# Moving a first pair's third score, its normalisations and its mask reads inside a software-pipelined attention, and FFN's first and last operands

## The chip, the cores and the metric

The kernel runs on one core of a Trainium2 chip. The metric is the device time of one execution in microseconds (us); the profile of one execution shows what each engine did in it. The engines are TensorE (PE in the rows, with PEld for its weight loads), VectorE (DVE), ScalarE (ACT), GpSimd (POOL), and SyncE (SP, here only the issuer of DMAs). Data lie in HBM, in SBUF (128 partitions) or in the 8 banks of PSUM, where TensorE writes.

## The reference, cut to what matters

384 nodes with 1024 features, a graph layer with 16 heads, and a feed-forward layer (FFN) with ternary weights:

```python
x = x + gnn(layernorm(x))            # [384, 1024]
x = x + ffn(layernorm(x))

# gnn: q, k, v = h@wq.T + bq, ...; q2, k2, v2 = q@wiq.T + biq, ... in 16 heads of 64
mask = full((N, N), -inf).at[src, dst].set(softplus(w)[edge_type - 1])   # 12672 edges
scores = einsum('hnd,hmd->hnm', q2, k2) * scale + mask[None]
attn = softmax(scores, axis=-1)
out = einsum('hnm,hmd->hnd', attn, v2)      # then @ wo.T + bo
# ffn: 4096 wide
Wq = clip(round(W / (mean(abs(W)) + 1e-5)), -1, 1)      # for W1 and W2
out = relu(x @ Wq1.T + b1) @ Wq2 + b2
```

## The kernel before

Every engine has its own program, written out by hand in the order in which it runs; the engines meet only at semaphores (`wait_ge`), and nothing reorders work. So an engine that waits for one thing also holds back all that is written behind it.

float32 products are made in three passes of float32r matmuls: each operand is split into a high part (`w_hi`, made by ScalarE or GpSimd with a copy) and the rest (`w_lo = raw - w_hi`, made by VectorE or GpSimd), and hi*hi, hi*lo and lo*hi are summed in PSUM. The weights come as slabs of 128x1024 through three places of the tile `raw`, in which SyncE puts them one after the other.

The 16 heads are worked in 8 **pairs**, and the pairs in 11 **turns** (`stage2(i)`, i = 0 to 10, on TensorE, ScalarE and VectorE alike). In turn i

- pair i is projected to its queries and keys: `proj(i, 0..5)`, 48 matmuls, six parts; parts 0 to 2 make the queries in one bank, parts 3 to 5 the keys in another. ScalarE and VectorE take the two banks out (`project_out(i, 0)`, `project_out(i, 1)`). The weights of pairs 1 and 2 are split by ScalarE and VectorE (`split_pair`), those of pairs 3 to 7 by GpSimd (`split_slot`);
- pair p = i - 2 has its scores made: `score(p, n)` for the three node tiles n, two heads each. VectorE adds the mask and takes the row's extreme (`mask_scores(p, k)`, k = 0 to 5, L914), ScalarE takes the exponential (`exp`, L605), VectorE divides by the sum (`norm`, L921 and L923), and TensorE transposes the result (`turn(p, k)`, L1270), two to a turn's place;
- pair f = i - 3 has its last transposes and its product with the values (`pv(f, h)`).

`score(p, n)` waits until `mask_scores` has emptied the two score banks of the scores before it (`score_max >= 6p + 2n`); so `score(p + 1, 0)` needs all six `mask_scores` of pair p. Turn 2 is the first with scores (p = 0), and turn 3 the first with f = 0.

The **mask** is scattered by GpSimd with 99 indirect DMAs into six tables in HBM. SyncE reads each table back by node tile (18 reads, L361 and L364), and VectorE merges the six into `mask_n[:, n]` with five `copy_predicated` for each node tile n (`make_mask(n)`, L900): tile 0 at the end of turn 1, tiles 1 and 2 in turn 2 ahead of the scores that need them. Meanwhile ScalarE sums the magnitudes of FFN's weights (`magnitudes`, L558), slab by slab, as SyncE brings them (`stream`).

From turn 8 on the places of the projections hold the output projection with `wo` (`out_part(y, kos)`, y the six parts of node tile and half). `split_out(k)` on ScalarE and `WO_BY_POOL` on GpSimd split its slabs; slab 5 (`wo_lo[:, 2]`) is VectorE's, in turn 8. `early_sums` on VectorE empties two banks at the end of turn 8, and `out_part(2, ...)`, which opens turn 9, waits for it.

**FFN** then runs over 32 tiles of the hidden width: `signs` (ScalarE) and `ternary` (VectorE) make a tile's two ternary operands, m = 0 for the first and m = 1 for the second product; `hidden(t, u)` is the first product (16 matmuls), `relu` and `act_low` make its two halves, and `output(t, u)` is the second product, 12 pairs of 512 columns over three node tiles. The last `output` fills y_done in the order of its six parts, and each part is scaled, summed and written out; parts (0, 1) and (1, 1) go over ScalarE and GpSimd (L725, L495), the other four over VectorE (L1121).

## Time and profile before

| what | us |
|---|---|
| three runs | 513.57, 512.52, 511.08 (median 512.52) |
| the profiled execution, its own time | 512.7 |
| its span, first to last instruction | 510.7 |
| TensorE busy | 471.0 (92%) |
| VectorE, ScalarE, GpSimd busy | 347.6, 319.1, 191.9 |
| granted TensorE clock, mean over the span | 0.98 of 2.4 GHz |

The stages on the time axis of the profile: layer norm to 12 us, projections of the graph layer to 152, turns 0 and 1 to 169.4, turns 2 to 10 to about 316, the rest of the output projection and the second layer norm to 338, FFN to 500.6, the writes out behind it. TensorE's idle time inside is in three places: about 9.5 us in turn 2, 2.2 us where turn 8 meets turn 9, and some 3.7 us between the second layer norm and FFN. In a timeline row the first number is the start in us from the span's start, the second the length of the row (of several instructions, where the row ends in x2 or more); a bracket is the engine's idle time ahead of it and who ended it. Line numbers are those of the kernel before.

### The profile page before, as it was taken

Reading aid. Unit: us, or ns where it says so; the run is one execution under the profiler, and the core shown is the slowest. Engines: PE = TensorE matmul, PEld = TensorE weight load, DVE = VectorE, ACT = ScalarE, POOL = GpSimd, SP = SyncE. Lnnn points to the kernel's source line nnn. Section 1 sums busy time; section 2 is a strip of 40 time slices with the busy share of each in tenths; the row PEclk is TensorE's granted clock in tenths of the full one; section 3 lists DMA queues with packets and bytes.
Section 4 is the critical chain, followed back from the end, with each engine's and each line's share of the span. In section 5 each row is a group of like instructions: output and inputs, shape, how many; then the busy total and the mean of one; then the engine's idle time right before and its main releaser. Section 6 shows DMA issues by size and latency. Waiting matters only on the chain.

```text
span 510.7 us, 8177 instructions
## 1 busy us (share of the span) xinstructions
PE 471.0 (92%) x2611; PEld 363.8 (71%) x2611; DVE 347.6 (68%) x809; ACT 319.1 (62%) x549; POOL 191.9 (38%) x166
## 2 busy tenths in 40 slices
PE   0999899999999849999999899889999999999992
PEld 0999899998889747899888587755555555555550
DVE  4988666776626787787887877876666655565642
ACT  7525777876657236789887655166666665656551
POOL 4678777777778051464457300001011000000001
PEclk9999999999999997999999899999999999999997
DMA  7996999999984971436563702026666655656513
GB/s 282 349 389 229 401 359 372 370 383 388 325 320 155 371 285 70 191 142 246 192 226 120 248 1 87 38 59 219 217 208 203 198 210 187 216 181 221 186 38 123
DMA packets 38644, 114.94 MB, mean 225 GB/s; under 512 B 7318, under 2 KB 12252, under 8 KB 38620
## 3 DMA queue, kind: packets, MB, share of 16 engines
q1 hardware_dynamic: 35452, 114.59, 62.8%
q0 software_dynamic: 3168, 0.06, 0.5%
q8 instruction: 11, 0.18, 0.1%
q14 instruction: 13, 0.11, 0.1%
HBM read 109.41 MB, written 5.21 MB: 224 GB/s over the span
## 4 chain that ended last, share of the span: by engine, by line
PE 79%; DVE 8%; DMA 5%; ACT 3%; SPq 2%; issue 1%; POOL 0%; POOLq 0%; DVEq 0%; ACTq 0%
PE bank L1345 16%; PE bank L1378 16%; PE bank L1141 13%; PE bank L1143 12%; PE bank L1142 12%; DMA stream<-in_ffn_slabs 4%; PE bank L1287 3%; PE bank L1259 3%; PE bank L1270 3%; DVE w_lo L786 1%; DVE mask_n L900 1%; SPq L364 1%; DMA xs<-in_x 1%; DVE probs L799 1%; ACT w_hi L542 1%
## 5 line engine op out<-in xcount | busy, mean ns | idle before, releaser
L455 POOL DMA_INDIRECT mask_table<-value,cell x99 | 109.4, 1105 | 32.2 <-issue 25.2
L987 DVE SCALAR_TENSOR_TENSOR tern<-stream,thr,sgn 128x1024 f16<-128x1024 f32 x64 | 79.5, 1280 | 20.2 <-PE bank L1378 18.4
L1345 PE MATMUL bank<-h_hi,tern 128*128 128x384 f16 (+2 forms) x272 | 83.6, 317 | 2.6 <-DVE h_lo L1075 2.6
L558 ACT ACTIVATE stream<-stream 128x1024 f32<-128x1024 f32 x64 | 67.6, 1059 | 27.1 <-DMA stream<-in_ffn_slabs 26.6
L1345 PE MATMUL bank<-h_lo,tern 128*128 128x384 f16 (+2 forms) x272 | 83.6, 317 | 0.0
L585 ACT ACTIVATE sgn<-stream,thr 128x1024 f16<-128x1024 f32 x64 | 69.9, 1134 | 2.4 <-DVE thr L977 2.4
L1141 PE MATMUL bank<-hT_hi,w_hi 128*128 128x384 f32 x184 | 61.7, 335 | 1.3 <-DVE w_lo L786 1.3
L1143 PE MATMUL bank<-hT_hi,w_lo 128*128 128x384 f32 x184 | 61.5, 334 | 0.0
L1142 PE MATMUL bank<-hT_lo,w_hi 128*128 128x384 f32 x184 | 61.5, 334 | 0.0
L1378 PE MATMUL bank<-tern,act_hi 128*128 128x512 f16 x192 | 57.3, 379 | 1.1 <-DVE act_lo L1106 1.1
L709 ACT ACTIVATE act<-bank,b1s,hs 128x384 f32<-128x384 f32 x32 | 21.4, 670 | 58.1 <-PE bank L1345 58.1
L1378 PE MATMUL bank<-tern,act_lo 128*128 128x512 f16 x192 | 57.3, 379 | 0.0
L786 DVE TENSOR_TENSOR w_lo<-raw,w_hi 128x1024 fp32r<-128x1024 f32 x33 | 40.4, 1224 | 18.8 <-ACT w_hi L542 18.8
L1106 DVE TENSOR_TENSOR act_lo<-act,act_hi 128x384 f16<-128x384 f32 x32 | 23.2, 725 | 43.3 <-ACT act_hi L713 43.3
L605 ACT ACTIVATE probs<-probs,sm 128x384 f32<-128x384 f32 x48 | 29.2, 609 | 33.7 <-DVE sm L914 33.0
L1141 PE MATMUL bank<-qkv_hi,w_hi 128*128 128x384 f32 x128 | 47.2, 369 | 0.0
L542 ACT ACTIVATE w_hi<-raw 128x1024 fp32r<-128x1024 f32 x34 | 35.9, 1056 | 15.4 <-DMA raw<-in_w_slabs 8.0
L1142 PE MATMUL bank<-qkv_lo,w_hi 128*128 128x384 f32 x128 | 44.2, 346 | 0.0
L1143 PE MATMUL bank<-qkv_hi,w_lo 128*128 128x384 f32 x128 | 44.1, 345 | 0.0
L490 POOL TENSOR_TENSOR xs<-xs,b2r 128x1024 f32<-128x1024 f32 x3 | 7.1, 2360 | 97.9 <-ACT act L709 97.9
L495 POOL TENSOR_TENSOR xs<-xs,raw 128x512 f32<-128x512 f32 x2 | 2.5, 1266 | 104.7 <-ACT raw L725 104.7
L1345 PEld LDWEIGHTS bank<-h_hi,tern 128*128 128x128 f16 x272 | 26.6, 98 | 20.4 <-DVE h_lo L1075 3.0
(186 smaller groups left out, 1003.9 us busy)
## 6 DMA issues: line engine op xcount, KB each, us to landing
stream<-in_ffn_slabs SPq DMA_DIRECT2D x128, 512.0 KB, 4.3
raw<-in_w_slabs SPq DMA_DIRECT2D x56, 512.0 KB, 5.6
probs<-key_scratch SPq DMA_DIRECT2D x11, 576.0 KB
mask_table<-zeros SPq DMA_DIRECT2D x5, 576.0 KB, 8.1
mask_table<-value,cell POOLq DMA_INDIRECT x99, 5.6
xs<-in_x SPq DMA_DIRECT2D x3, 512.0 KB, 4.8
out<-xs SPq DMA_DIRECT2D x6, 256.0 KB, 2.2
hT_hi<-mask_table SPq DMA_DIRECT2D x6, 192.0 KB, 4.2
```

The source lines that it names most:

```text
L455: g.indirect_dma_start(out=tables[t], out_offset=bass.IndirectOffsetOnAxis(ap=cell[:, c:c + 1], axis=0), in_=value[:, c:c + 1], in_offset= ...
L542: a.activation(w_hi[:, s % 3], raw[:, s % 3], ACT.Copy).then_inc(w_hi_made, 1)
L558: a.activation(stream[:, g % 4], stream[:, g % 4], ACT.Abs, accum_out=gacc[:, g:g + 1]).then_inc(gamma_done, 1)
L585: a.activation(sgn[:, m, u], stream[:, 2 * m + u], ACT.Sign, bias=thr[:, m:m + 1]).then_inc(sgn_made, 1)
L605: a.activation(probs[:, k], probs[:, k], ACT.Exp, bias=sm[:, 0, k:k + 1], scale=-1.0, accum_out=sm[:, 2, k:k + 1]).then_inc(exped, 1)
L786: v.tensor_tensor(w_lo[:, s % 3], raw[:, s % 3], w_hi[:, s % 3].bitcast(F32), ALU.subtract).then_inc(w_lo_made, 1)
L987: v.scalar_tensor_tensor(out=tern[:, m, u], in0=stream[:, 2 * m + u], scalar=thr[:, m:m + 1], in1=sgn[:, m, u], op0=ALU.is_gt, op1=ALU.min ...
L1141: t_.matmul(outp, l_hi, r_hi, start=first, stop=False)
L1142: t_.matmul(outp, l_hi, r_lo, start=False, stop=False)
L1143: return t_.matmul(outp, l_lo, r_hi, start=False, stop=last)
L1345: ins = t_.matmul(bank[BANK_HID + u][:, at], tern[:, 0, u, ko * P:(ko + 1) * P], h[:, ko, at], start=(ko == 0 and part == 0), stop=(ko == ...
L1378: ins = t_.matmul(bank[BANK_Y + 2 * n + c][:], (act_hi, act_lo)[part][:, u, n * P:(n + 1) * P], tern[:, 1, u, c * 512:(c + 1) * 512], star ...
```

## The change

No computation is added or left out. What moves:

1. **Turn 1 and 2, SyncE.** The first node tile's reads of tables 0 to 3 are issued ahead of the slab for pair 2's keys, not behind it; tables 4 and 5 and the twelve other reads stay behind it.
2. **Turn 1, VectorE.** `project_out(1, 1)` and `split_pair(1, 1)` leave the end of turn 1 (its function returns after `make_mask(0)`) and stand in turn 2 behind `mask_scores(0, 0)` and `(0, 1)`.
3. **Turn 2.** TensorE runs `score(0, 2)` behind `proj(2, 5)`, not between parts 3 and 4. VectorE runs `norm(0, 2)` and `(0, 3)` ahead of `make_mask(2)`, not behind `mask_scores(0, 5)`. ScalarE runs `exp(0, 4)` and `(0, 5)` in turn 3.
4. **Turn 3, TensorE.** `score(1, 0)` stands behind `proj(3, 2)`, not behind `proj(3, 0)`, and `proj(3, 3)` follows it directly; both parts leave their places further back.
5. **Turn 8.** `wo_lo[:, 2]` goes from VectorE to GpSimd.
6. **Turns 9 and 10, FFN's first operands.** The thresholds, `signs` (0,0,0) and (0,0,1) and `ternary` (0,0,0) stand at the end of turn 9; `ternary` (0,0,1), and the sign and ternary of (1,1,0), in turn 10.
7. **The end.** The last loop iteration of FFN on TensorE is written out, and the last two outputs go by node tile: output 30 for tiles 0 and 1, output 31 for tile 0, output 30 for tile 2, output 31 for tiles 1 and 2.

The diff, cut to its core:

```diff
-WO_BY_POOL = (3, 4, 6, 7)
+WO_BY_POOL = (3, 4, 5, 6, 7)
...
+            def first_reads(ts):
+                for t in ts:
+                    sp.wait_ge(scattered[t], 16 * SIZES[t])
+                    sp.dma_start(table_part(t, 0), table_dram(t, 0)).then_inc(table_in[t], 16)
             for i in range(1, PAIRS + 1):
                 for j in range(2):
+                    if i == 2 and j == 1:
+                        sp.wait_ge(slab_done, STAGE1)
+                        sp.wait_ge(keys_used, BLOCKS)
+                        first_reads(range(TABLES - 2))
                     fetch_pair(i, j)
...
                 if i == 2:
+                    first_reads(range(TABLES - 2, TABLES))
...
# ScalarE, stage2
+                if f == 0:
+                    exp(f, 4)
+                    exp(f, 5)
...
-                exp(p, 4)
-                exp(p, 5)
+                if p != 0:
+                    exp(p, 4)
+                    exp(p, 5)
...
+                if i == TURNS - 2:
+                    eng.wait_ge(gsum_all, 2)
+                    signs(0, 0, 0)
+                    signs(0, 0, 1)
...
# VectorE, stage2
                 if p == 0:
+                    project_out(i - 1, 1)
+                    split_pair(i - 1, 1)
                     norm(p, 0)
                     norm(p, 1)
...
-                if i >= PAIRS:
+                if i >= PAIRS or p == 0:
                     norm(p, 2)
                     norm(p, 3)
...
                 if i == LAG - 1:
                     make_mask(0)
+                    return
...
-                if i == PAIRS:
-                    dve.wait_ge(w_hi_made, STAGE2 + 2 * BY_POOL + 3)
-                    v.tensor_tensor(wo_lo[:, 2], raw[:, WO_IN_SLOT[2]], wo_hi[:, 2].bitcast(F32),
-                                    ALU.subtract).then_inc(wo_lo_made[2], 1)
...
+                if i == TURNS - 2:
+                    thresholds()
+                    ternary(0, 0, 0)
...
# TensorE, stage2
                 proj(i, 0)
-                score(p, 0)
+                if f != 0:
+                    score(p, 0)
                 proj(i, 1)
+                if f == 0:
+                    proj(i, 2)
+                    score(p, 0)
+                    proj(i, 3)
...
-                score(p, 2)
+                if p != 0:
+                    score(p, 2)
                 proj(i, 4)
                 proj(i, 5)
+                if p == 0:
+                    score(p, 2)
...
# TensorE, the end
-            output(FT - 1, 1, last=True)
+            hidden(FT - 2, 0)
+            output(FT - 3, 1)
+            hidden(FT - 1, 1)
+            output(FT - 2, 0, tiles=range(2))
+            output(FT - 1, 1, last=True, tiles=(0,))
+            output(FT - 2, 0, tiles=(2,))
+            output(FT - 1, 1, last=True, tiles=(1, 2))
```

VectorE's order in the second half of turn 2, before. `bank0` holds pair 2's queries, `bank3` and `bank4` two scores; L900 is `make_mask(2)`, L914 `mask_scores(0, 4)` and `(0, 5)`, L921 and L923 `norm(0, 2)`.

```order
L822 SCALAR_TENSOR_TENSOR hT_lo<-bank0,bias,hT_hi 128x384 [waits proj_hi_made]
L932 TENSOR_TENSOR pT_lo0<-bank6,pT_hi0 128x3x128 [waits turn_hi]
L932 TENSOR_TENSOR pT_lo1<-bank5,pT_hi1 128x3x128 [waits turn_hi]
L900 COPY_PREDICATED mask_n<-hT_hi 128x384 [waits rest_in2]
L900 COPY_PREDICATED mask_n<-hT_hi 128x384 [waits pre]
L900 COPY_PREDICATED mask_n<-hT_lo 128x384 [waits pre] x2
L900 COPY_PREDICATED mask_n<-probs 128x384 [waits pre]
L914 ISA probs,sm<-bank3,mask_n 128x384 [waits scored,mask_made2]
L914 ISA probs,sm<-bank4,mask_n 128x384 [waits scored,mask_made2]
L921 RECIPROCAL sm<-sm 128x1 [waits exped]
L923 TENSOR_SCALAR probs,unit<-probs,sm 128x384 [waits inv_made]
```

And of the change (its line numbers are ten higher: L931 and L933 are `norm(0, 2)`, L910 `make_mask(2)`, L924 `mask_scores`):

```order
L931 RECIPROCAL sm<-sm 128x1 [waits exped]
L933 TENSOR_SCALAR probs,unit<-probs,sm 128x384 [waits inv_made]
L832 SCALAR_TENSOR_TENSOR hT_lo<-bank0,bias,hT_hi 128x384 [waits proj_hi_made]
L942 TENSOR_TENSOR pT_lo0<-bank6,pT_hi0 128x3x128 [waits turn_hi]
L942 TENSOR_TENSOR pT_lo1<-bank5,pT_hi1 128x3x128 [waits turn_hi]
L910 COPY_PREDICATED mask_n<-hT_hi 128x384 [waits rest_in2]
L910 COPY_PREDICATED mask_n<-hT_hi 128x384 [waits pre]
L910 COPY_PREDICATED mask_n<-hT_lo 128x384 [waits pre] x2
L910 COPY_PREDICATED mask_n<-probs 128x384 [waits pre]
L924 ISA probs,sm<-bank3,mask_n 128x384 [waits scored,mask_made2]
L924 ISA probs,sm<-bank4,mask_n 128x384 [waits scored,mask_made2]
```

The two norms (the second, with the same two rows again, is left out) moved from behind the five mask copies and two mask_scores to ahead of them; pair 2's queries and the two transposed halves now stand behind the norms.

VectorE around the last mask copy of tile 0, before; `bank1` holds pair 1's keys, and the second row here is the split of pair 2's key weights:

```order
L900 COPY_PREDICATED mask_n<-probs 128x384 [waits table_in5,pre]
L822 SCALAR_TENSOR_TENSOR hT_lo<-bank1,bias,hT_hi 128x384 [waits proj_hi_made]
L963 TENSOR_TENSOR w_lo<-raw,w_hi 128x1024 [waits w_hi_made]
L914 ISA probs,sm<-bank3,mask_n 128x384 [waits scored,mask_made0]
L914 ISA probs,sm<-bank4,mask_n 128x384 [waits scored,mask_made0]
```

And of the change:

```order
L910 COPY_PREDICATED mask_n<-probs 128x384 [waits table_in5,pre]
L924 ISA probs,sm<-bank3,mask_n 128x384 [waits scored,mask_made0]
L924 ISA probs,sm<-bank4,mask_n 128x384 [waits scored,mask_made0]
L832 SCALAR_TENSOR_TENSOR hT_lo<-bank1,bias,hT_hi 128x384 [waits proj_hi_made]
L973 TENSOR_TENSOR w_lo<-raw,w_hi 128x1024 [waits w_hi_made]
```

The first two `mask_scores` overtook two instructions.

SyncE's queue of DMAs from pair 2's slabs on, before (each row is one DMA, x2 two):

```order
L337 DMA raw<-in_w_slabs 128x1024 [waits w_lo_made] x2
L361 DMA mask_n<-mask_table 128x384 [waits scattered0,keys_used,slab_done]
L361 DMA hT_hi<-mask_table 128x384 [waits scattered1]
L361 DMA hT_hi<-mask_table 128x384 [waits scattered2]
L361 DMA hT_lo<-mask_table 128x384 [waits scattered3]
L361 DMA hT_lo<-mask_table 128x384 [waits scattered4]
L361 DMA probs<-mask_table 128x384 [waits scattered5]
```

And of the change:

```order
L337 DMA raw<-in_w_slabs 128x1024 [waits w_lo_made]
L354 DMA mask_n<-mask_table 128x384 [waits scattered0,keys_used,slab_done]
L354 DMA hT_hi<-mask_table 128x384 [waits scattered1]
L354 DMA hT_hi<-mask_table 128x384 [waits scattered2]
L354 DMA hT_lo<-mask_table 128x384 [waits scattered3]
L337 DMA raw<-in_w_slabs 128x1024 [waits w_lo_made]
L354 DMA hT_lo<-mask_table 128x384 [waits scattered4]
L354 DMA probs<-mask_table 128x384 [waits scattered5]
```

Four reads overtook the second slab; behind the sixth both queues are the same, twelve more reads and then pair 3's slab.

## Rows read from the trace of the kernel before

**Rows 1.** Timeline of TensorE in turns 2 and 3: start, us, ..., [idle before <-releaser]

```profile
171.55 0.34 PE L1259 MATMUL bank<-k_hi,q_lo 64*128 64x384 f32 x2
...
175.58 0.44 PE L1259 MATMUL bank<-k_hi,q_hi 64*128 64x384 f32 x2 [1.90 <-DVE sm L914]
...
192.67 1.63 PE L1270 MATMUL bank<-ident,probs 128*128 128x128 f32 x6 [6.80 <-DVE probs L923]
...
197.11 0.44 PE L1259 MATMUL bank<-hT_hi,q_hi 64*128 64x384 f32 x2
...
210.05 0.82 PE L1270 MATMUL bank<-ident,probs 128*128 128x128 f32 x6
```

**Rows 2.** Timeline of VectorE in turns 2 and 3, the same columns

```profile
172.84 0.60 DVE L822 SCALAR_TENSOR_TENSOR hT_lo<-bank,bias,hT_hi 128x384 fp32r<-128x384 f32 x1
...
174.49 0.55 DVE L914 CUSTOM_DVE_ANT_0 probs<-bank,mask_n 128x384 f32<-128x384 f32 x1
...
179.80 1.29 DVE L900 COPY_PREDICATED mask_n<-probs 128x384 f32<-128x384 int32 x1
...
183.60 0.62 DVE L822 SCALAR_TENSOR_TENSOR hT_lo<-bank,bias,hT_hi 128x384 fp32r<-128x384 f32 x1 [1.43 <-ACT hT_hi L635]
...
186.30 3.88 DVE L900 COPY_PREDICATED mask_n<-hT_lo 128x384 f32<-128x384 int32 x2
...
194.29 0.62 DVE L822 SCALAR_TENSOR_TENSOR k_lo<-bank,bias,k_hi 128x384 fp32r<-128x384 f32 x1 [0.94 <-ACT k_hi L635]
...
197.94 0.56 DVE L914 CUSTOM_DVE_ANT_0 probs<-bank,mask_n 128x384 f32<-128x384 f32 x1 [0.65 <-PE bank L1259]
...
200.58 1.02 DVE L932 TENSOR_TENSOR pT_lo<-bank,pT_hi 128x384 fp32r<-128x384 f32 x2 [1.60 <-ACT pT_hi L613]
...
207.41 0.56 DVE L914 CUSTOM_DVE_ANT_0 probs<-bank,mask_n 128x384 f32<-128x384 f32 x1 [0.64 <-PE bank L1259]
...
209.10 0.16 DVE L921 RECIPROCAL sm<-sm 128x1 f32<-128x1 f32 x1
```

**Rows 3.** The mask copies by form: ns min/median/max, first and last start us

```profile
L900 DVE COPY_PREDICATED mask_n<-hT_lo x6: 591/594/2579, 171.1 to 187.6; 128x384 f32<-128x384 int32 x6
```

**Rows 4.** Timeline of GpSimd in turn 2

```profile
179.51 1.13 POOL L464 CAST w_hi<-raw 128x1024 fp32r<-128x1024 f32 x1 [12.46 <-DMA raw<-in_w_slabs]
...
187.22 2.53 POOL L466 TENSOR_TENSOR w_lo<-raw,w_hi 128x1024 fp32r<-128x1024 f32 x1
```

**Rows 5.** Timelines of SyncE and ScalarE in turn 2

```profile
167.55 0.44 SPq L361 DMA_DIRECT2D probs<-mask_table  x1
...
180.75 1.06 ACT L558 ACTIVATE stream<-stream 128x1024 f32<-128x1024 f32 x1 [4.36 <-DMA stream<-in_ffn_slabs]
```

**Rows 6.** The page, part 6: a table's read, KB each, median us to landing

```profile
hT_hi<-mask_table SPq DMA_DIRECT2D x6, 192.0 KB, 4.2
```

**Rows 7.** Timelines of VectorE and TensorE where turn 8 meets turn 9

```profile
286.20 1.22 DVE L1046 TENSOR_TENSOR wo_lo<-raw,wo_hi 128x1024 fp32r<-128x1024 f32 x1
...
288.07 0.50 PE L1141 MATMUL bank<-w_hi,hT_hi 128*128 128x512 f32 x1 [2.19 <-DVE xs L997]
```

**Rows 8.** Busy time by stretch, TensorE (PE) first; PEclk is the granted clock

```profile
288.00:293.00 5.00, 4.93 (x17) 3.36 (x18) 3.97 (x14) 1.42 (x4) 2.08 (x1) 0.66 0.57 231
```

**Rows 9.** Timelines of ScalarE and TensorE in turn 10 and at FFN's start

```profile
304.94 0.87 ACT L613 ACTIVATE pT_hi<-bank 128x384 fp32r<-128x384 f32 x2 [1.41 <-PE bank L1270]
...
311.25 0.44 PE L1287 MATMUL bank<-pT_hi,v 128*128 128x384 f32 x1 [0.63 <-DVE pT_lo L932]
...
339.59 0.59 PE L1378 MATMUL bank<-tern,act_hi 128*128 128x512 f16 x2 [1.11 <-DVE act_lo L1106]
```

**Rows 10.** Timelines of TensorE, VectorE and GpSimd at the program's end

```profile
495.29 0.59 PE L1378 MATMUL bank<-tern,act_hi 128*128 128x512 f16 x2
...
496.75 0.56 DVE L1106 TENSOR_TENSOR act_lo<-act,act_hi 128x384 f16<-128x384 f32 x1 [2.50 <-ACT act_hi L713]
...
501.00 1.26 POOL L495 TENSOR_TENSOR xs<-xs,raw 128x512 f32<-128x512 f32 x1
```

More of the change, by code:

```diff
@@ L164, in gnn_ffn_kernel @@
         wo_lo = sb("wo_lo", [P, KO - 3, D], F32R, late)
+        tern = sb("tern", [P, 2, 2, D], F16, late)
+        sgn = sb("sgn", [P, 2, 2, D], F16, late)
         b2r = sb("b2r", [P, D], F32, late)
-        sgn = sb("sgn", [P, 2, 2, D], F16, late)
-        tern = sb("tern", [P, 2, 2, D], F16, late)
         h2_hi = sb("h2_hi", [P, KO, N], F16, late)
@@ L351, in _ @@
                 if i == 2:
-                    sp.wait_ge(slab_done, STAGE1)
-                    def table_dram(t, n, till):
-                        return tables[t][n * P * N:till * P * N].rearrange("(n p m) o -> p n (m o)", n=till - n, p=P)
-                    sp.wait_ge(keys_used, BLOCKS)
-                    for t in range(TABLES):
-                        sp.wait_ge(scattered[t], 16 * SIZES[t])
-                        sp.dma_start(table_part(t, 0), table_dram(t, 0, 1)[:, 0]).then_inc(table_in[t], 16)
+                    first_reads(range(TABLES - 2, TABLES))
                     for n in range(1, NT):
                         for t in range(TABLES):
-                            sp.dma_start(table_part(t, n), table_dram(t, n, n + 1)[:, 0]).then_inc(rest_in[n - 1], 16)
+                            sp.dma_start(table_part(t, n), table_dram(t, n)).then_inc(rest_in[n - 1], 16)
             for k in range(3, KO):
@@ L650, in stage2 @@
                     split_out(3)
-                if i == TURNS - 1:
-                    eng.wait_ge(gsum_all, 2)
-                    signs(0, 0, 0)
                 exp(p, 0)
@@ L660, in stage2 @@
                 if i == TURNS - 1:
-                    signs(0, 0, 1)
+                    signs(1, 1, 0)
                 gamma(2)
@@ L695, in ln_high @@
                                  scale=H_SCALE).then_inc(ln_hi, 1)
-            signs(1, 1, 0)
             root(1, slice(0, 2))
@@ L1005, in stage2 @@
                 norm(f, 5)
-                if i == TURNS - 1:
-                    thresholds()
-                    ternary(0, 0, 0)
                 mask_scores(p, 0)
@@ L1016, in stage2 @@
                     ternary(0, 0, 1)
+                    ternary(1, 1, 0)
                 if p == 0:
+                    project_out(i - 1, 1)
+                    split_pair(i - 1, 1)
                     norm(p, 0)
@@ L1040, in stage2 @@
                     pv_low(f)
[L1041 removed]
+                if 0 < p and i < PAIRS:
                     norm(p, 2)
                     norm(p, 3)
[L1044 to L1047 removed]
                 project_out(i, 1)
@@ L1077, in ln_low @@
                         op0=ALU.mult, op1=ALU.subtract).then_inc(ln_lo, 1)
-            ternary(1, 1, 0)
             for n in range(2):
@@ L1299, in stage2 @@
                 score(p, 1)
-                proj(i, 2)
+                if f != 0:
+                    proj(i, 2)
                 pv(f, 0)
@@ L1304, in stage2 @@
                 turn(p, 1)
-                proj(i, 3)
-                score(p, 2)
+                if f != 0:
+                    proj(i, 3)
+                if p != 0:
+                    score(p, 2)
                 proj(i, 4)
                 proj(i, 5)
+                if p == 0:
+                    score(p, 2)
                 turn(p, 2)
@@ L1366, in _, with output @@
             hidden(1, 1, 2 * P)
-            def output(t, u, first=False, last=False):
+            def output(t, u, first=False, last=False, tiles=range(NT)):
                 pe.wait_ge(tern_made, t * 2 + 2)
                 pe.wait_ge(act_lo_made, t + 1)
-                for n in range(NT):
+                for n in tiles:
                     by_half = last and n == NT - 1
@@ L1382, in output @@
                             ins.then_inc(y_done, 1)
-                if not last:
+                if not last and n == NT - 1:
                     ins.then_inc(y_step, 1)
             output(0, 0, first=True)
-            with pe.Fori(1, FT // 2) as i:
+            with pe.Fori(1, FT // 2 - 1) as i:
                 for u in range(2):
```

3 lines of the change are left out of this document (2 added, 1 removed).

## The prediction

> **What bounds the kernel now.** I read the page first: TensorE is busy 92% of the span, so only its idle and slow stretches can be won. The waits and then TensorE's timeline place them. Turns 0 and 1 and turns 3 to 8 have none. In turn 2 there are two, in front of score(0, 1), 1.90 us, and of turn(0, 2), 6.80 us, which ends at 192.67 [rows 1]; a short third stands in front of score(0, 2). Behind the long one the clock is at its lower level: the six transposes at 192.67 take 1.63 us where the same six at 210.05 take 0.82 [rows 1]. The reader is to see that VectorE ends each of these waits, and that VectorE itself, from 172.84 to 197.94, hardly ever waits [rows 2]. So turn 2 is VectorE's, and its price is read from VectorE's queue: what stands ahead of the instruction that TensorE needs.
>
> Two mask copies in that queue are far longer than their kind: 1.29 us, and 3.88 us for two, where a copy takes 0.594 at the median and one took 2.579 [rows 2, 3]. GpSimd's rows lie exactly there: its copy runs from 179.51 to 180.64 and the mask copy that began at 179.80 ends 0.45 us behind it; its subtraction runs from 187.22 to 189.75, and the pair of mask copies ends at 190.18, 0.43 behind it [rows 2, 4]. The loss is 0.70 + 2.69 = 3.4 us. I take it that such a mask copy stands still while GpSimd works on SBUF.
>
> The other wait is in front of out_part(2, ...) at 288.07, 2.19 us, released by the first of early_sums, which stands behind a 1.22 us subtraction of `wo_lo` [rows 7]. Behind it the clock of the stretch 288 to 293 is 0.66 [rows 8].
>
> **The change, turn 2.** I follow VectorE from mask_scores(0, 0) to mask_scores(1, 0), since between the two it has the same work before and after, in another order, but for one piece. Before: 174.49 to 197.94 = 23.45 us, of which 1.43 + 0.94 + 0.65 = 3.0 are waits and 3.4 the losses to GpSimd [rows 2]; 17.05 are left. Added is what mask_scores(0, 0) overtakes, project_out(1, 1) and split_pair(1, 1), 172.84 to 174.49 = 1.65 us. Together 18.7.
>
> When does it begin? score(0, 0) is there at 171.55 + 0.34 = 171.9 [rows 1]. Table 5's read was issued at 167.55 [rows 5]; a slab and the reads of tables 0 to 3 now don't stand right ahead of it, which puts it at 166.0 to 167.5, and with the 4.2 us to landing [rows 6] and a mask copy of 0.6 the mask of tile 0 is whole at 170.8 to 172.3. Table 5's last scatter cannot be later than 167.55, since the read that waits for it went then. I take 172.0; the other end costs 0.4. The reads that move cost nothing elsewhere: the slab that they overtake waits for a w_lo in both kernels, and SyncE stood there until shortly before the first read; the four tables are complete by then, or the reads would not have followed each other at 0.47 us as they did.
>
> What waits are new? norm(0, 2) must wait for exp(0, 2), which stands on ScalarE behind a magnitude whose slab landed at 180.75 [rows 5]. SyncE gets to that slab up to 1.5 us earlier, so with the magnitude's 1.2 us exp(0, 2) starts between 180.5 and 182, and norm(0, 2) 0.8 later. mask_scores(0, 3) is over at about 180.2: 172.0, plus two mask_scores (1.0), the 1.65, two norms (1.5), five mask copies (3.0) and two mask_scores. If only the exponential has to be waited for it is 0.3 us, if the slab is late up to 2. I take 0.9. For the losses to GpSimd I keep 3.4: the splits of pair 3 still fall into the same two make_masks, because the slab, the banks and the masks all move forward by 1.5 to 5 us.
>
> So mask_scores(1, 0) comes at 172.0 + 18.7 + 0.9 + 3.4 = 195.0, not 197.94: 2.9 us. TensorE is further ahead than that. It has done proj(3, 1) and (3, 2) by then, 15 more matmuls, and its waits in front of score(0, 1) and turn(0, 2) shrink, but a new one stands in front of score(1, 0), which now needs mask_scores(0, 5) behind make_mask(2): I expect 2 to 4 us of wait there, at about 190 to 191. What counts is when TensorE is the bound again. From mask_scores(1, 0) to the end of norm(1, 2), which is where its neighbour's reciprocal starts, VectorE took 209.10 - 197.94 = 11.16 us, with 1.60 and 0.64 us of waits [rows 2]. The second was for TensorE and goes, and 0.2 of the first: 10.3. TensorE began turn(1, 2) only at 210.05, 12.1 us behind mask_scores(1, 0), since it had matmuls to do first [rows 1]; now it has done them and stands there 10.4 behind. That is 1.7 more, and from here on TensorE is the bound again. Turn 2 gives 2.9 + 1.7 = 4.6 us.
>
> Bounds: no loss to GpSimd and 0.3 of new wait, 4.6 + 3.4 + 0.6 = 8.6. One more GpSimd subtraction of 2.5 us [rows 4] inside a make_mask, 2.1; two more, -0.4.
>
> Here the Trainium skill has a rule (SBUF — State Buffer, section Who interferes with whom): VectorE and GpSimd share a pair of SBUF ports, an instruction with two SBUF inputs takes part in it against a GpSimd instruction that reads SBUF, whoever starts first keeps it for the whole instruction and the other fully blocks. The two long copies agree, to 0.45 us. By the rule the order of arrival decides each time, so the sum can be 4.6 + 3.4 (VectorE always first) or the -0.4 of above (GpSimd first three times): it speaks for a wide range, and against this change as far as it brings GpSimd's work forward into the masks.
>
> **Turn 8 to 9.** early_sums starts 1.1 us earlier without the 1.22 us subtraction [rows 7]. TensorE then waits 1.1 us, not 2.19. A wait of 1.11 us at FFN's start is followed by full speed, 0.59 us for a pair of 512 columns as later on [rows 9], so I expect that the clock doesn't fall: 5 us at 0.66 are 1.7 us lost [rows 8]. Together 2.8; without the clock 1.1. On GpSimd the subtraction goes between two others; its reader is out_part(2, 4..5) some 6 us on, so the two extra microseconds of GpSimd lie beside other work.
>
> **Turns 9 and 10.** Two signs of 1.1 us now stand ahead of ScalarE's transposed halves at 304.94, which had 1.41 us of idle time ahead of them [rows 9]: they come 0.8 to 0.9 late, and so does turn(7, 4) behind the norm. Against that, the wait of 0.63 at 311.25 [rows 9], behind a ternary of 1.3 us that has gone from there, falls away. Net 0.2 us lost (bounds 0 and 0.9). The sign and ternary of (1, 1, 0) lie in the shadow of TensorE, which has matmuls without a gap to the second layer norm.
>
> **The end.** Output 30 begins at 495.29, and a node tile takes twice the 0.43 us at which its pairs follow each other. Two tiles end at 497.0, but act_lo is there at 496.75 + 0.56 = 497.3 [rows 10]: a new wait of 0.3 us. All tiles but the first end 0.3 later, the first 0.5 earlier. The last sum on GpSimd started at 501.00 directly behind its first [rows 10]; the first now starts 0.5 earlier and the second 0.0 to 0.3 late. I take 0, bounds -0.3 and 0.4. Writing out one loop iteration costs nothing that a row shows.
>
> **Sum.** Against the profiled execution's own 512.7: 4.6 + 2.8 - 0.2 + 0 = 7.2, so 505.5. The median of the runs is 0.2 lower: 505.3.
>
> **The rivals.**
> - *GpSimd misses the masks* (chance 0.17). The slab of pair 3 lands a little later against VectorE than before. For it: the loss at 179.80 caught only the last of five copies. Against: nothing moves that slab back. Up to 3.4 + 0.6 more: about 501.3.
> - *One more hit* (0.19). GpSimd's first subtraction starts while copies of make_mask(1) are still to come, or pair 4's split reaches make_mask(2), because TensorE frees the banks earlier and GpSimd waited for just that. 2.5 us: 507.8.
> - *The stall only moves* (0.07). Two more hits: mask_scores(0, 4) no earlier than before, and TensorE stands in front of score(1, 0) for what it saved at turn(0, 2). Turn 2 gives -0.4: 510.3. This is the case in which the reordering doesn't do what it says.
> - *The clock falls at turn 9 all the same* (0.11): 507.0.
> - *Slower* (0.04): one mechanism, TensorE's clock in turns 2 to 4. The long wait is cut into several short ones, and if these keep the clock at 1.2 GHz through a whole turn, its 13 us of matmuls become 26. It decides from about 7 us of such work on, which eats the gain; a whole turn gives 511 to 515. Against it: by 197.11 a score's first pair takes the 0.44 us of the one at 175.58, so the fall behind the 6.80 us was over in under 4.4 us, while TensorE went on [rows 1].
>
> **How the numbers follow.** The forecast has 0.42 and by itself 503.5 to 506.7. Down to 501.0 the first rival is held, up to 509.3 the second and the fourth; outside are most of the third and the last, and the ends. A measurement of this kernel tells 0.5%, 2.6 us, from no change; that is 509.9. Faster: 0.42 + 0.17 + 0.19 + 0.11 less 0.01 = 0.88; within: 0.08; slower: 0.04.
>
> **What would show it.** Right: score(0, 1) without a wait of over 0.5 us and mask_scores(0, 0) near 172; turn(0, 2) at 182 to 184; a wait of 2 to 4 us in front of score(1, 0), ended by VectorE's L924; turn(1, 2) some 5 us earlier than 210; mask copies of over 1 us in two places. In turn 9 a wait of 1.1 us and full clock. At the end a wait of 0.3 us in front of output 31. Wrong: if mask_scores(0, 0) still starts after 173.5, the tables were the bound; if a mask copy takes over 2 us in make_mask(1) as well, the second rival has come.

## The result and the profile after the change

| | before | after |
|---|---|---|
| median of the runs, us | 512.49 (4 runs, 511.08 to 513.57) | 505.89 (4 runs, 504.54 to 508.56) |
| ratio | | 0.9879, 95% interval 0.9848 to 0.9909 |
| the profiled execution, its own time; its span | 512.7; 510.7 | 508.56; 506.5 |
| TensorE busy; granted clock, mean | 471.0; 0.98 | 469.1; 0.99 |

The change saves 6.2 us (4.7 to 7.8) by the ratio. (The ratio here and below compares all runs of the two kernels; it is not the quotient of their medians, which would give 6.6 us.) The profiled execution is the slowest of the four, and the change was run once more beside the experiments: 505.28 (504.16 to 508.23, 6 runs) against 511.59, ratio 0.9885 (0.9857 to 0.9912), profiled at 505.57. Below, "the first" and "the second" profile of the change are these two. They differ by 3.0 us, and reading them side by side explains more than either alone.

TensorE's waits in the first profile (waited for: us in total, times, longest):

```profile
PE bank L1278 <- DVE pT_lo L942: 5.3, 1, 5.3
PE bank L1278 <- DVE probs L933: 2.7, 7, 1.3
PE bank L1267 <- DVE sm L924: 1.9, 1, 1.9
PE bank L1149 <- DVE xs L1007: 1.1, 1, 1.1
```

The 6.80 us in front of turn(0, 2) [rows 1] are 5.3, the 1.90 in front of score(0, 1) stands as it was, and the 2.19 where turn 8 meets turn 9 [rows 7] is 1.1. VectorE in turn 2, first profile:

```profile
168.36 3.41 DVE L910 COPY_PREDICATED mask_n<-hT_hi 128x384 f32<-128x384 int32 x2
...
173.69 0.56 DVE L924 CUSTOM_DVE_ANT_0 probs<-bank,mask_n 128x384 f32<-128x384 f32 x1
...
185.97 0.16 DVE L931 RECIPROCAL sm<-sm 128x1 f32<-128x1 f32 x1 [4.01 <-ACT probs L611]
...
188.90 2.40 DVE L910 COPY_PREDICATED mask_n<-hT_hi 128x384 f32<-128x384 int32 x2
...
197.09 0.55 DVE L924 CUSTOM_DVE_ANT_0 probs<-bank,mask_n 128x384 f32<-128x384 f32 x1
```

ScalarE, GpSimd and SyncE of the same execution:

```profile
184.19 1.06 ACT L564 ACTIVATE stream<-stream 128x1024 f32<-128x1024 f32 x1 [8.60 <-DMA stream<-in_ffn_slabs]
...
165.32 0.97 POOL L461 DMA_INDIRECT mask_table<-value,cell  x1 [0.30 <-issue]
166.29 1.06 POOL L470 CAST w_hi<-raw 128x1024 fp32r<-128x1024 f32 x1
...
169.83 0.32 SPq L354 DMA_DIRECT2D probs<-mask_table  x1
```

VectorE and TensorE, second profile:

```profile
171.58 0.56 DVE L924 CUSTOM_DVE_ANT_0 probs<-bank,mask_n 128x384 f32<-128x384 f32 x1 [0.78 <-PE bank L1267]
...
176.92 1.91 DVE L910 COPY_PREDICATED mask_n<-hT_lo 128x384 f32<-128x384 int32 x2
178.87 2.63 DVE L910 COPY_PREDICATED mask_n<-probs 128x384 f32<-128x384 int32 x1
...
182.87 0.16 DVE L931 RECIPROCAL sm<-sm 128x1 f32<-128x1 f32 x1 [0.30 <-ACT probs L611]
...
193.95 0.56 DVE L924 CUSTOM_DVE_ANT_0 probs<-bank,mask_n 128x384 f32<-128x384 f32 x1 [1.06 <-PE bank L1267]
...
182.63 0.44 PE L1267 MATMUL bank<-k_hi,q_hi 64*128 64x384 f32 x2 [2.06 <-DVE sm L924]
...
185.56 1.51 PE L1278 MATMUL bank<-ident,probs 128*128 128x128 f32 x6 [2.14 <-DVE pT_lo L942]
...
204.53 0.55 PE L1278 MATMUL bank<-ident,probs 128*128 128x128 f32 x3 [0.35 <-DVE probs L933]
```

In the first, the last scatter's issue ended at 166.3 and not at 162.6 as before; table 5's read went at 169.83 and not at 167.55 [rows 5]; everything behind it in SyncE's queue was later too, so the magnitude's slab landed at 184.19 and exp(0, 2) and norm(0, 2) stood behind it: 4.01 us of idle VectorE. In the second the last scatter's issue ended at 162.2, mask_scores(0, 0) came at 171.58, norm(0, 2) waited 0.30 us, and turn(1, 2) began at 204.53, 5.5 us before 210.05 [rows 1].

The 5 us from turn 9's start on (columns as in [rows 8]; PEclk, the granted clock, is the third number from the right), which were at 0.66 before:

```profile
284.90:289.90 5.00, 4.96 (x28) 3.66 (x30) 3.95 (x13) 2.34 (x6) 2.40 (x1) 1.00 0.81 327
```

### The profile page after: what moved, and what is told of

Read it like the earlier page. It is cut to its first block, busy times and chain, and to the rows that moved or that the text cites. A ratio compares the mean times of both kernels' runs of the same rounds, so it can differ in the third digit from the quotient of the medians.

```text
span 506.5 us, 8173 instructions
## 1 busy us (share of the span) xinstructions
PE 469.1 (93%) x2611; PEld 362.0 (71%) x2611; DVE 347.7 (69%) x808; ACT 320.0 (63%) x549; POOL 197.6 (39%) x167
## 4 chain that ended last, share of the span: by engine, by line
PE 56%; DMA 17%; DVE 9%; issue 6%; POOL 5%; ACT 4%; SPq 1%; POOLq 0%; DVEq 0%; ACTq 0%
PE bank L1363 16%; PE bank L1396 16%; DMA mask_table<-value,cell 15%; PE bank L1149 5%; PE bank L1151 5%; PE bank L1150 5%; POOL mask_table L461 5%; PE bank L1295 2%; PE bank L1267 2%; PE bank L1278 2%; DVE probs L933 2%; DMA stream<-in_ffn_slabs 2%; DVE pT_lo L942 1%; ACT probs L611 1%; DVE probs L924 1%
## 5 line engine op out<-in xcount | busy, mean ns | idle before, releaser
L461 POOL DMA_INDIRECT mask_table<-value,cell x99 | 113.3, 1145 | 31.7 <-issue 24.1
```

The source lines that it names most:

```text
L461: g.indirect_dma_start(out=tables[t], out_offset=bass.IndirectOffsetOnAxis(ap=cell[:, c:c + 1], axis=0), in_=value[:, c:c + 1], in_offset= ...
```

## The experiments

### Round 1: each part alone on the kernel before

Parts 1 to 4 were taken together, then part 5, part 6 and part 7 by themselves: each kernel is the kernel before with only those pieces of the diff above.

> The kernel before with parts 1 to 4 alone (turns 1 to 3). Theory T: VectorE's chain in turn 2 is worth what was forecast, less what late scatters take: the profiled run of the change had its last scatter done at 166.3 instead of 162.6 and gained only some 1.5 us there, the median of its runs 2 to 3 more. So 512.5 - 4.0 = 508.5 (507.5 to 509.5), and its profile shows mask_scores(0,0) at 172 to 174, later where GpSimd's 99 scatter instructions sum to more than 110 us. Rival R1 (the stall only moves): 511 to 512.5. Rival R2 (the forecast's own 4.6): 507.9; told from T only if the sum of the other parts is more than 2.6.

Measured: 506.38 (504.56 to 510.03, 7 runs), before 512.31, ratio 0.9905 (0.9873 to 0.9938): 4.9 us (3.2 to 6.5). It was profiled at 509.18, the second slowest of the seven, although its last scatter's issue ended early, at 161.3. There mask_scores(0, 0) is at 173.01 and waits for TensorE, 1.82 us, not for the tables: a subtraction on VectorE from 162.73, in turn 1, took 3.21 us beside GpSimd's subtraction of 162.45 to 164.86, and TensorE waited 0.77 us for it. So an early end of the scatters can have a price too: GpSimd gets to its first split while VectorE still subtracts. turn(1, 2) is at 205.88. The rival R1 is out. T (4.0) and R2 (4.6) both lie in the interval.

> The kernel before with part 5 alone (the low part of wo's slab 5 to GpSimd). Theory T: wait in front of out_part(2, ...) falls from 2.19 to 1.1 us, and the clock stays at its upper level, 2.8 us in all: 509.7. Rival: the fall of the clock doesn't come from this wait alone and comes again: 1.1 us, 511.4. In the profile the stretch of 5 us behind the wait has a granted clock of 1.00 by T, about 0.66 by the rival.

Measured: 510.10 (509.24 to 511.75, 12 runs), ratio 0.9964 (0.9949 to 0.9980): 1.8 us (1.0 to 2.6). The clock behind the wait, in the column PEclk, decides for T:

```profile
PE bank L1137 <- DVE xs L997: 1.1, 1, 1.1
```

```profile
288.50:293.50 5.00, 4.98 (x28) 3.70 (x30) 3.92 (x13) 2.35 (x6) 2.40 (x1) 1.00 0.81 327
```

From the start of this wait to FFN's first product (330.86 before, behind a wait for the second layer norm), the trace before has 330.86 - 288.07 + 2.19 = 44.98 us, this one 42.36: 2.62. The mechanism is as forecast, 2.8; timed, 2.8 lies just outside the interval, and the rival's 1.1 lies in it: it is the clock that decides, and it does so in all fourteen profiles. In the four kernels without part 5 this wait is 2.19 to 2.23 us and the 5 us behind it are at 0.66; in the ten with it the wait is 1.06 to 1.13 us and they are at 1.00.

> The kernel before with part 6 alone (FFN's first operands a turn earlier). The trace of the change has a new wait of 1.27 us in front of turn(7, 4) and lost one of 0.63 us at the product with the values, so 0.2 to 0.7 us slower: 512.7 to 513.2. Rival: the ternary of the second tile, done before the second layer norm, saves time at FFN's start: 511.5 to 512.

Measured: 511.87 (507.87 to 512.33, 12 runs), ratio 0.9983 (0.9960 to 1.0005), no difference that can be told. The expected 0.2 to 0.7 us more than before isn't borne out (at most 0.3 by the interval), and the rival's 511.5 to 512 holds the median. Its reason does not: at FFN's start the waits are those of before. On the same stretch the trace has 44.68 us, 0.30 less than before; the wait of 0.63 us is gone, and the new one at turn(7, 4) is only 0.52: alone, part 6 costs nothing.

> The kernel before with part 7 alone (the last two outputs by node tile). Forecast: nothing, 512.5 (-0.3 to +0.4). Rival: the earlier first tiles free the chain over ScalarE and GpSimd and the last write leaves 0.5 us earlier: 512.0; or the unrolled last iteration costs a fetch of code at its start, 0.5 to 1 us: 513 to 513.5.

Measured: 511.93 (507.79 to 513.54, 12 runs), ratio 1.0000 (0.9976 to 1.0024). Nothing, as forecast; but the interval, 1.2 us to either side, would hide the first rival's 0.5 us, and it is the trace that excludes both. From FFN's first product to the last instruction it has 179.82 us, as have the trace before and both of the change, and TensorE has no gap where the written-out iteration begins. The new wait is there, and TensorE ends 0.44 us later against FFN's start, while GpSimd's last sum stands where it stood, 5.7 us behind the start of output 30:

```profile
494.83 0.60 PE L1378 MATMUL bank<-tern,act_hi 128*128 128x512 f16 x2
...
497.00 0.59 PE L1378 MATMUL bank<-tern,act_hi 128*128 128x512 f16 x2 [0.27 <-DVE act_lo L1106]
...
500.55 1.26 POOL L495 TENSOR_TENSOR xs<-xs,raw 128x512 f32<-128x512 f32 x1 [0.40 <-ACT raw L725]
```

(494.83 is output 30's start; before, 495.29 and about 501.00 [rows 10].)

The four sum to 4.9 + 1.8 + 0.9 + 0 = 7.6 us against 6.2 for all: within the intervals they add up.

### Round 2: what turn 2 still loses

```diff
# m_scatter (GpSimd, and SyncE's waits)
-            for c in range(CH):
+            for c in range(CH - TABLES):
-                    sp.wait_ge(scattered[t], 16 * SIZES[t])
+                    sp.wait_ge(scattered[t], 16 * (SIZES[t] - 1))
# m_gamma (ScalarE, stage2; gamma(2) is turn 2's first magnitude)
-                gamma(2)
+                if i != LAG:
+                    gamma(2)
                 exp(p, 2)
...
                 turn(p, 1)
+                if i == LAG:
+                    gamma(2)
                 gamma(0)
# m_pool (GpSimd, the split of wo's first slab and of pair 3's two)
-                g.tensor_copy(w_hi[:, slot], raw[:, slot])
+                g.tensor_copy(w_hi[:, slot, :8], raw[:, slot, :8])
```

(and w_lo of m_pool in the same way.)

> The kernel after the change once more, to which the three others of this call are compared. By its first runs 0.9879 of before, 506.0. Theory T (GpSimd's scatters set the spread): in its profile mask_scores(0, 0) stands at 172 to 173 if the last scatter instruction begins before 163, and later if after; the wait at turn(0, 2) is over 4 us only in the second case.

Measured: 505.28, as told above. In the second profile the last scatter begins at 161.20, mask_scores(0, 0) stands at 171.58 (0.4 us below T's range) and the wait at turn(0, 2) is 2.14 us; in the first 165.32, 173.69 and 5.27. The other profiles with the change's order of turn 2 agree on the wait: only_turns and m_scatter with scatters from 159.67 and 155.03 at the last have 2.14 and 2.00, no_ops and p_wait with 163.98 and 166.56 have 4.86 and 4.20. That is T's mechanism. That it alone sets the spread of the times is not shown: the run of only_turns profiled above had early scatters and was slow.

> The change without the last six of the 99 scatters (the last six columns of edges, 768 edges, are left out of the mask), so that the tables are complete some 7.6 us earlier. Theory T (late scatters hold up the reads, the slabs behind them and so norm(0, 2)): 1 to 2 us faster than the change in the median, 504.5, with less spread from run to run, and no run above 506.5. Rival R1 (slab of turn 2 is late by the DMAs' own backlog, scatters or not): same as the change, within 0.5 us. Rival R2 (GpSimd's first split now falls into VectorE's work of turn 1 that TensorE waits for): 0.5 to 1 us slower.

Measured: 505.61 (504.28 to 506.18, 5 runs), ratio 0.9874 (0.9853 to 0.9894). The median is the change's: T is wrong there, and R1's number holds. R1's reason doesn't, for the slab isn't late (norm(0, 2) waits 0.30 us). Its profile has the last scatter at 155.0 and mask_scores(0, 0) at 171.94 all the same, with 0.81 us of wait for TensorE. GpSimd still holds three copies of make_mask(1) (1.29, 2.64 and 1.28 us), one more than in the second profile of the change. So in a usual execution the tables don't bound turn 2. No run is above 506.2, where of the change's ten 4 are above 506.5; that is as T had it, but five runs are too few to show it.

> The change, with ScalarE's first magnitude of turn 2 behind its two transposed halves and not ahead of exp(0, 2). In the profile of the change exp(0, 2) stood behind that magnitude until 185.25, when mask_scores(0, 2) had been done at 181.4. Theory S (that slab is the price of the norms moved ahead): norm(0, 2) follows mask_scores(0, 3) within 0.5 us, turn(0, 2) comes 3 to 4 us earlier where the slab is late and not at all where GpSimd has already delayed mask_scores(0, 2); 1 to 2 us faster than the change in the median, 504.5. Rival (VectorE does the same sum of work until mask_scores(1, 0), and the time shows up as a wait in front of score(1, 0)): under 0.5 us.

Measured: 505.49 (503.98 to 506.45, 5 runs), ratio 0.9871 (0.9850 to 0.9893): the same median, so S's 1 to 2 us aren't there and the rival's number holds. Its profiled execution was one with early scatters, in which GpSimd had held mask_scores(0, 2) back until 182.02; norm(0, 2) then waited 0.30 us, as it does without the edit. That is the case in which S expects nothing; a late execution of this kernel was not profiled. The wait in front of score(1, 0) that the rival speaks of isn't there.

> The change with GpSimd's splits of wo's first slab and of pair 3's two slabs cut to 8 of 1024 columns (their other columns are left as they were), so that GpSimd hardly touches SBUF from turn 1 to turn 2. Theory P (the mask copies of over 1 us stand still for GpSimd, 3.4 us in the trace before): no mask copy over 0.75 us, and 2.5 to 4 us faster than the change: 502.5. Rival (the copies are long because 12 reads of tables and 3 slabs arrive in SBUF just then): mask copies of over 1 us stay, and the time is that of the change within 1 us.

Measured: 502.61 (501.47 to 508.13, 6 runs), ratio 0.9841 (0.9802 to 0.9880), 2.7 us under the change by the medians. By the time alone the gain isn't shown, since this interval and the change's (0.9857 to 0.9912) overlap; the copies decide. The mask copies of the second profile of the change, and of this kernel (ns min/median/max, first and last start):

```profile
L910 DVE COPY_PREDICATED mask_n<-hT_lo x6: 591/600/1278, 168.9 to 187.7; 128x384 f32<-128x384 int32 x6
L910 DVE COPY_PREDICATED mask_n<-probs x3: 592/605/2627, 170.2 to 188.3; 128x384 f32<-128x384 int32 x3
```

```profile
L910 DVE COPY_PREDICATED mask_n<-hT_lo x6: 594/599/608, 168.2 to 185.5; 128x384 f32<-128x384 int32 x6
L910 DVE COPY_PREDICATED mask_n<-probs x3: 592/595/599, 169.4 to 186.1; 128x384 f32<-128x384 int32 x3
```

The same reads and slabs arrive in SBUF, and the long copies are gone: theory P's mechanism is shown, its rival is out. GpSimd's rows beside the two long ones of the change, second profile:

```profile
177.02 1.36 POOL L470 CAST w_hi<-raw 128x1024 fp32r<-128x1024 f32 x1 [10.43 <-DMA raw<-in_w_slabs]
178.46 2.59 POOL L472 TENSOR_TENSOR w_lo<-raw,w_hi 128x1024 fp32r<-128x1024 f32 x1
```

The pair of copies from 176.92 ends 0.45 us behind the cast, the copy from 178.87 0.45 behind the subtraction.

### Round 3: keeping GpSimd out of the masks

```diff
# p_wait (GpSimd, the splits of pairs 3 to 7; LAG is 2)
             for i in range(BY_POOL - 1, PAIRS):
+                if i == LAG:
+                    pool.wait_ge(mask_made[1], 1)
                 split_slot(2, KO + 4 + i, STAGE2 + 2 * i + 1)
                 if i > LAG:
                     pv_low(i - LAG - 1)
+                if i == LAG:
+                    pool.wait_ge(mask_made[2], 1)
                 split_slot(0, KO + 5 + i, STAGE2 + 2 * i + 2)
```

> The change, with two waits added on GpSimd: the split of pair 3's first slab waits until make_mask(1) is done, that of its second until make_mask(2) is done. Theory P (a mask copy stands still behind GpSimd, and that is what turn 2 still loses): no mask copy over 0.75 us in make_mask(1) and (2); the run with GpSimd's splits cut away was 2.7 us faster than the change, and of that 2.0 to 2.7 come here: 502.6 to 503.3. Rival Q (the second slab of pair 3, split only at 187 to 190, is then late for proj(3, 3)): TensorE waits 1 to 3 us in turn 3 for GpSimd's w_lo, and 0 to 1 us is left of the gain: 504.5 to 505.5.

Measured: 502.50 (502.09 to 508.82, 6 runs: four within 0.6 us, two at 506.38 and 508.82), ratio 0.9831 (0.9792 to 0.9870). In its profile no copy of make_mask(1) and (2) is over 0.62 us (make_mask(0), which no wait guards, has a pair of 3.26). So the mechanism is P's again. The medians are 2.8 us apart, but this interval overlaps the change's too, and it reaches up to 505.2, into Q's range; the gain is timed clear of noise only in the two kernels below that have these waits and more.

> The change without part 6 (FFN's first signs and ternaries in their old places). Theory: in the change the two signs at the end of turn 9 delay exp(7, 4), and turn(7, 4) waits 1.29 us where before nothing was waited for, against 0.63 us that part 6 saves at the product with the values; from turn 9's start (its wait included) to the last tile's first product took 42.36 us with part 5 alone and 42.86 with all parts. So 0.5 us faster than the change: 504.9. Rival (part 6 alone took 0.33 us off the same stretch): 0.3 us slower than the change, 505.6.

Measured: 506.54 (503.20 to 508.76, 6 runs), ratio 0.9889 (0.9845 to 0.9932). The timing can't tell. The trace can: 42.41 us from the start of turn 9's wait to FFN's first product (the product that the expectation means), where both profiles of the change have 42.86 and 42.85. The other traces bear it out: all seven with parts 5 and 6 have 42.81 to 42.86, the three with part 5 and without part 6 have 42.36 to 42.41. TensorE in turn 10 of the change, second profile, and without part 6:

```profile
301.08 0.55 PE L1278 MATMUL bank<-ident,probs 128*128 128x128 f32 x3 [1.29 <-DVE probs L933]
```

```profile
301.91 0.55 PE L1279 MATMUL bank<-ident,probs 128*128 128x128 f32 x3 [0.18 <-DVE probs L933]
...
305.15 0.44 PE L1296 MATMUL bank<-pT_hi,v 128*128 128x384 f32 x1 [0.61 <-DVE pT_lo L942]
```

So with part 5 in, part 6 costs 0.44 us on this stretch, and alone it saved 0.30: with TensorE 2.6 us further ahead, what stands in front of the last transposes comes to count (the wait at turn(7, 4) is 1.27 us, where part 6 alone has 0.52). My wording of the path in the expectation was off: the two signs stand behind exp(7, 4), and it is pair 7's transposed halves (298.78) that they delay, and with them VectorE's low halves and norms.

> The change with GpSimd's two waits and with the first magnitude of turn 2 behind the transposed halves. Theory: by itself the second edit did nothing, since GpSimd delayed mask_scores(0, 2) as much as the slab delayed exp(0, 2); with the mask copies free, norm(0, 2) stands 1.57 us behind exp(0, 2) (trace with the splits cut away), and of this 1.0 to 1.3 us come back: 1 us faster than with the waits alone, 502. Rival (TensorE's lower clock behind its stall, or its own matmuls, are then the bound): within 0.3 us of the waits alone.

Measured: 502.90 (501.60 to 504.00, 6 runs), ratio 0.9820 (0.9787 to 0.9852). The median is that of the waits alone within 0.4 us, near what the rival had (0.3). Of the rival's two reasons the lower clock isn't there: behind turn(0, 2) it stays at 1.00. Two runs at 506 and 508, as with the waits alone, don't occur among the six. This interval lies clear below the change's. The profiled executions of both were late ones, the last scatter over at 167.9 and 166.5: VectorE's wait for exp(0, 2) is 3.77 us in the one and 0.30 in the other, TensorE's at turn(0, 2) 4.20 and 1.56, the times 508.82 and 504.00. The medians show no worth of the magnitude edit; what it is worth in a late execution these two can't price, beyond that the 3.77 us of wait are gone (one execution of each, 4.8 us apart, and p_wait's scatters were 1.4 us later).

> All three: GpSimd's two waits, the magnitude moved back, part 6 undone. If the three add up: 2.3 + 1.0 + 0.5 = 3.8 us under the change, 501.6. If only GpSimd's waits count: 503.0.

Measured: 502.00 (501.25 to 503.02, 6 runs), ratio 0.9815 (0.9783 to 0.9847), against 0.9885 (0.9857 to 0.9912) of the change: faster than both kernels, about 10 us under before and 3.3 to 3.6 under the change. The sum expected was 501.6, and 503.0 without the last two; 502.0 lies between, and the runs can't tell the two apart. TensorE in turns 2 and 3 of this kernel, its clock there, and the clock of the change (second profile) in the same stretch:

```profile
182.98 0.98 PE L1286 MATMUL bank<-ident,probs 128*128 128x128 f32 x6 [1.56 <-DVE pT_lo L949]
...
190.07 0.41 PE L1157 MATMUL bank<-qkv_hi,w_hi 128*128 128x384 f32 x1 [1.16 <-POOL w_lo L472]
```

```profile
185.00:190.00 5.00, 3.91 (x25) 3.34 (x23) 4.83 (x15) 2.73 (x9) 3.49 (x3) 1.00 0.56 229
```

```profile
185.00:190.00 5.00, 4.44 (x16) 4.47 (x17) 4.83 (x12) 3.43 (x8) 0.00 (x0) 0.50 0.82 315
```

The wait at turn(0, 2) is 1.56 us and the clock stays at its upper level; in the change (last fence) it was at 0.50, the lower one, behind 2.06 and 2.14 us of wait. The wait of p_wait's rival Q is there as well, 1.16 us in front of proj(3, 3) for GpSimd's later split, but does not eat the gain.

## Why the prediction was right, and where not

The time (505.3 against 505.9 and, the second time, 505.3) and the sum by parts hold. Between the trace before and the second profile: up to turn 9's wait 285.88 - 280.93 = 4.95 us (4.6 in the forecast), from there to FFN's first product 44.98 - 42.85 = 2.13 (2.8 - 0.2 = 2.6), behind it 0.0 (0). That the sum is so near is in part luck: several terms below were off and cancelled.

- *mask_scores(0, 0) at 172.0.* 171.58 in the second profile, 173.69 in the first. "Table 5's last scatter cannot be later than 167.55" took one execution's queue for a bound. In 13 profiles, before and after, the last scatter ended between 160.1 and 167.9 (the kernel with six fewer left aside). The prediction's test, "if mask_scores(0, 0) still starts after 173.5, the tables were the bound", came true in the first profile and is no verdict on the change: m_scatter shows that they aren't in the median.
- *Losses to GpSimd, 3.4 kept in two make_masks.* 2.7 in the second profile (0.7 and 2.0), all in make_mask(1); in the first 2.2 in make_mask(0) and 1.2 in make_mask(2). The size was near, the places were not: who meets whom changes from execution to execution. The prediction's second test, a mask copy of over 2 us in make_mask(1), came true in the second profile (2.63 us), and yet the second rival hadn't come: it counts on one hit more, and here make_mask(2) had none, since GpSimd was through with pair 3 at 184.81, before that mask began at 185.80. "The splits of pair 3 still fall into the same two make_masks" was wrong.
- *A new wait of 0.9 for norm(0, 2), up to 2.* 0.30 and 4.01. The mechanism (exp behind the magnitude's slab) was named; its upper bound was half of what came, since I moved the slab forward with SyncE's queue and never back with the scatters. turn(0, 2), forecast at 182 to 184, began at 185.56 and 188.67: in the second profile both losses to GpSimd now stood ahead of norm(0, 2), in the first this wait did.
- *mask_scores(1, 0) at 195.0 and 1.7 more until turn(1, 2).* 193.95 in the second profile, and turn(1, 2) 10.58 us behind it, for 12.11 before [rows 1, 2]: 4.0 and 1.5 us gained. The 1.05 us beyond the forecast are 0.4 of earlier start, 0.7 of less loss to GpSimd, 0.6 of less new wait and 0.4 of less work (0.3 of it the wait in front of norm(0, 0), at 175.83 before, which the sum counted as work), less the 1.06 of the next point. At turn 9's wait 4.95 of these 5.5 were left; where the rest went stays open. In the first profile the gain was 0.85 at mask_scores(1, 0) and 2.62 in all at turn(1, 2), which stands at 207.43.
- *2 to 4 us of wait in front of score(1, 0).* None; mask_scores(1, 0) even waited 1.06 us for TensorE. Here a step of the prediction failed: at that place TensorE was behind, not VectorE. The wait stood in front of score(0, 2), 2.06 us, which I hadn't named, and behind turn(0, 2) TensorE ran at its lower clock, so it came to score(1, 0) late. I had let TensorE run ahead at full speed.
- *Turn 8 to 9.* 1.09 us of wait at full clock, as put. 2.6 in the trace for 2.8, 1.8 timed.
- *Turns 9 and 10.* The wait of 0.63 fell away and one of 1.27 us appeared at turn(7, 4); 0.2 was forecast, 0.44 to 0.50 it is, within the bounds given (0 and 0.9).
- *The end.* A wait of 0.28 us, net nothing.

## What to carry over

Where two engines share a resource and meet by chance, one profile shows one draw: take a second profile, and read from both what changes places, before a wait is put down to the edit. Ask of each moved instruction what it will wait for in a late execution too (here a magnitude's slab, whose sum is wanted only in turn 9, stood in front of an exponential that TensorE wants). And a wait added on an engine with time to spare (GpSimd) is a cheap edit beside reordering the engine that it disturbs: with two such waits and the magnitude moved the kernel is 2.4 us under the change by the medians, half of the 4.9 that parts 1 to 4 gave.

## What the runs showed of the hardware

**Scatters stand still behind VectorE's subtractions.** The lateness of the scatters isn't random in kind. In the first profile of the change 99 indirect DMA issues on GpSimd took 113.3 us; 68 of them took 1.1 us or less, most 0.97, and 31 of them 1.16 to 1.96. All 31 begin while VectorE runs a 128x1024 subtraction with both inputs in SBUF (37 begin in one), and none of the other 62 is long. One such meeting, GpSimd and VectorE:

```profile
161.83 1.91 POOL L461 DMA_INDIRECT mask_table<-value,cell  x1 [0.30 <-issue]
...
161.67 1.23 DVE L973 TENSOR_TENSOR w_lo<-raw,w_hi 128x1024 fp32r<-128x1024 f32 x1 [0.33 <-ACT w_hi L605]
```

The issue ends 0.84 us behind the subtraction's end, and nearly all the 31 end 0.83 to 0.86 behind theirs. The fourteen profiles, counted in this way, have 23 to 33 long ones each, 402 in all, and one of them (1.104 us, m_gamma) begins outside a subtraction. Nearly every issue that begins inside a subtraction (483 of 502) takes its usual 0.97 us or ends 0.84 us behind the subtraction, whichever is later, to within 0.04 us. What the 99 issues take beyond 0.97 us each sums to 11.0 to 18.7 us. Between the two profiles of the change it is 17.3 against 13.2, and the 4.1 us between them is what the scatters ended later by. VectorE's subtraction isn't held in turn: of the 444 that begin during an issue all but two take at most 1.25 us. This is read from traces; no kernel here changed it alone. The Trainium skill (SBUF — State Buffer, section Who interferes with whom) infers that a two-input tensor_tensor does not hold up GpSimd's making of descriptors, since that needs only the pair's other interface; these rows speak against it for an indirect issue, and the measurement decides. Such an issue also has its addresses (`cell`) in SBUF, so it may be a read of them that is held up; no run tells the two apart.

**GpSimd's cast counts too.** VectorE's mask copies (two SBUF inputs) stood still for GpSimd's cast, 1.91 us for a pair, as for its subtraction. VectorE's instructions with one input in PSUM didn't: in the first profile two of them took 1.01 us together (187.97) inside GpSimd's subtraction of 187.85 to 190.22, and the mask copies behind them 2.40. That an instruction with at most one SBUF input stays out of this is what the Trainium skill states (SBUF — State Buffer, section Who interferes with whom), and these rows agree. That whoever starts first keeps the ports, as the prediction took over from there, did not always hold. In the first profile a subtraction of VectorE began 0.44 us ahead of GpSimd's cast of 166.29, while the last scatter's issue still ran, and was held all the same until 1.09 us behind the cast's end:

```profile
165.85 2.59 DVE L973 TENSOR_TENSOR w_lo<-raw,w_hi 128x1024 fp32r<-128x1024 f32 x1 [0.32 <-ACT w_hi L605]
```

The profile of p_wait_gamma has the same (2.58 us from 166.03). These are the two of the 444. Why the cast came first stays open.

**The clock behind a stall.** Behind turn 9's wait it fell in all four profiles with 2.19 us or more, and in none of the ten with 1.13 or less. Behind 1.56 us of wait at turn(0, 2) the granted clock stayed at 1.00 (2.4 GHz; best and p_wait_gamma); behind 2.14 us, with 2.06 us shortly before it, five microseconds ran at 0.50 (1.2 GHz). From the second profile of the change to best, turn(0, 2) came 2.58 us earlier (182.98), turn(1, 2) 3.82 (200.71), although TensorE waited 1.16 us for GpSimd in between. The length of a wait alone doesn't decide, though. In front of score(0, 1) TensorE waited 1.90 us before [rows 1] and 1.87 in the first profile of the change; the three microseconds behind it were at 0.68 before:

```profile
175.50:178.50 3.00, 2.92 (x14) 2.58 (x15) 2.60 (x10) 0.89 (x4) 0.00 (x0) 0.68 1.06 412
```

and at full clock in the first profile of the change:

```profile
175.50:178.50 3.00, 2.47 (x16) 1.90 (x15) 2.89 (x9) 0.10 (x2) 0.00 (x0) 1.00 1.05 359
```

The order of the work doesn't decide alone either: the kernels with part 5 alone and with part 6 alone are the same up to turn 8, and in front of score(0, 2) TensorE waited 1.67 us (until 180.87) in the one and 1.69 (until 180.95) in the other; the three microseconds behind it were at 0.64 in the first and at 1.00 in the second. What tells such pairs apart stays open; no run here was made for it.
